# First FFN with products in PSUM, own tokens first at its end, values from two weight matrices, spreading matrices built earlier

### What is the reference?

```python
x = x + 0.5 * ffn(layernorm(x))        # FFN 1, own and prefix tokens
x = x + attention(layernorm(x))
x = x + 0.5 * ffn(layernorm(x))        # FFN 2, own tokens

def ffn(h):                            # 16 experts of width 176, 6 chosen, and 2 shared ones
    scores = sigmoid(h @ gate_weight.T)
    comb = 2.5 * normalised(top 6 of scores, inside the best 2 of 4 groups)
    out = sum_e comb[:, e] * ((silu(h @ G[e].T) * (h @ U[e].T)) @ D[e].T)
    return out + (silu(h @ SG.T) * (h @ SU.T)) @ SD.T

def attention(x):                      # C = 256, 16 heads of 16
    xx = concat([x[1:2], x[:-1]]) - x  # difference to the token before
    r, k, v, g = ((x + xx * tm_m) @ W_m.T for m in "rkvg")     # g through a sigmoid
    # per head: o_t = r_t (S + u k_t v_t);  S = w S + k_t v_t
    return layernorm((o * g) @ Wo.T) * ln_w + ln_b
```

### Which lines change?

Five things are done together. The products of the first FFN go to the PSUM banks T instead of the SBUF tile `inter`, and GpSimd scales the silu of steps 3 and 4 before the product. In the first routing, `product(0)` comes ahead of all routing steps, `piece_low(3)` after the first of them. In the last `down`, the own tokens come first, and VectorE adds, and takes the statistics, one token block after the other. For the values, GpSimd makes two matrices, Wv*tm_v and Wv-Wv*tm_v, and TensorE multiplies them with the token before and the token itself; the mixed inputs of v are gone, and the prefix projection has four products instead of two. Three of the four spreading matrices are made in steps 9 to 11 of the first FFN, and the mixing for r moves behind `v_low`.

```diff
-LATE = (2, 3, 4)
+SPREAD_AT = 9
+LATE = (2,)
...
+        def inter_of(s):
+            if s < STEPS_1:
+                return T[s % 2][:, 0:width(s)]
+            return inter[:, s % NR, 0:width(s)]
...
             for k in range(K):
-                nc.gpsimd.tensor_scalar(v_mixed[:, k, :], aw[:, MIX.index("v"), k, :], par("tm_v", k), None,
+                nc.gpsimd.tensor_scalar(v_last[:, k, :], v_this[:, k, :], par("tm_v", k), None,
                                         ALU.mult).then_inc(v_mixed_done, 1)
+            pool.wait_ge(v_mixed_done, K)
+            nc.gpsimd.tensor_tensor(v_this, v_this, v_last, ALU.subtract).then_inc(v_mixed_done, 1)
...
-            pool.wait_ge(pre_scaled, 2 * K)
-            nc.gpsimd.tensor_tensor(xm["v"][:, :, 0:P], xm["v"][:, :, 0:P], ha[:, :, 1:P + 1],
-                                    ALU.add).then_inc(xm_pre_done, 1)
...
             for s in range(6, STEPS_1):
                 silu(s)
                 it_high(s - 1)
                 for i in pieces_in(s):
                     piece_high(i)
+                if SPREAD_AT <= s < SPREAD_AT + 3:
+                    spread_matrices(s - SPREAD_AT)
             it_high(STEPS_1 - 1)
             load_table(2, ACT.Sqrt)
-            spread_matrices(0)
-            spread_matrices(1)
+            spread_matrices(3)
             norm_root(N_A0)
             norm_root(N_A1)
-            spread_matrices(2)
             wait_all_split(act)
             act.wait_ge(h_turned, 3)
             nc.scalar.copy(ha[:, :, P + 1:SEQ + 1], by_k(half(T[0], 0))).then_inc(ha_done, 1)
-            spread_matrices(3)
             load_table(1, ACT.Exp)
...
-            scale_prefix("v")
...
             piece_low(2)
-            def first_product():
-                product(0)
-                piece_low(3)
-            route(False, first_product, lambda: product(1))
+            product(0)
+            route(False, lambda: piece_low(3), lambda: None, lambda: product(1))
             it_low(0)
             it_low(1)
             piece_low(4)
             product(2)
             piece_low(5)
             piece_low(6)
+            scale_first()
             product(3)
-            scale_first()
             it_low(2)
+            piece_low(7)
             product(4)
-            piece_low(7)
...
-            for t in (PRE, OWN):
+            for t in (OWN, PRE):
                 add_ffn(t, STEPS_1 - 1, x[:, t, :])
-            dve.wait_ge(ffn_added, 2)
-            for t in (OWN, PRE):
-                nc.vector.bn_stats(stats[:, t, :], x[:, t, :]).then_inc(ln_stats, 1)
-            for t in (OWN, PRE):
-                norm_mean(N_A0 + t)
+                dve.wait_ge(ffn_added, t + 1)
+                norm_stats(N_A0 + t, x[:, t, :])
...
             def own_values_project(bank, done):
+                pe.wait_ge(v_mixed_done, K + 1)
                 for c in range(K):
                     for kk in range(K):
-                        nc.tensor.matmul(by_k(half(bank, 0))[:, c, :], aw[:, MIX.index("v"), kk, cols],
-                                         ha[:, kk, P + 1:SEQ + 1], start=(kk == 0), stop=False)
-                    if c == 0:
-                        pe.wait_ge(v_mixed_done, K)
-                        pe.wait_ge(xx_done, 1)
+                        nc.tensor.matmul(by_k(half(bank, 0))[:, c, :], v_this[:, kk, cols],
+                                         ha[:, kk, P + 1:SEQ + 1], start=(c == 0 and kk == 0), stop=False)
+                pe.wait_ge(ha_pre, 1)
+                for c in range(K):
                     for kk in range(K):
-                        mm = nc.tensor.matmul(by_k(half(bank, 0))[:, c, :], v_mixed[:, kk, cols],
-                                              xx[:, kk, P:SEQ], start=False, stop=(kk == K - 1))
+                        mm = nc.tensor.matmul(by_k(half(bank, 0))[:, c, :], v_last[:, kk, cols],
+                                              ha[:, kk, P:SEQ], start=False, stop=(c == K - 1 and kk == K - 1))
...
+            def prefix_values_project(bank, done):
+                for kk in range(K):
+                    nc.tensor.matmul(half(bank, 0), ha[:, kk, 1:P + 1], v_this[:, kk, :], start=(kk == 0), stop=False)
+                for kk in range(K):
+                    mm = nc.tensor.matmul(half(bank, 0), ha[:, kk, 0:P], v_last[:, kk, :], start=False,
+                                          stop=(kk == K - 1))
```

### What did one profiled run look like?

The page is one execution under the profiler, slowest core; times in us unless marked ns, Lnnn a source line. Parts: engine busy times, 40 slices in busy tenths (PEclk is TensorE's granted clock), DMA queues, the critical chain, the costliest instruction groups (busy, mean ns, idle before and its releaser), DMA issues.

```text
span 130.7 us, 2337 instructions; the slowest of 8 cores (129.5 to 130.7 us)
## 1 busy us (share of the span) xinstructions
PE 120.6 (92%) x860; PEld 111.6 (85%) x860; DVE 85.9 (66%) x169; ACT 62.2 (48%) x115; POOL 42.5 (33%) x50
## 2 busy tenths in 40 slices
PE   5969999997999999998988999996879999999992
PEld 5949999996899999998986899884679888888991
DVE  0675999789966696658567699997363674430441
ACT  3545666595446663564398869600017223131220
POOL 4010000556236423433652268968100031232200
PEclk9995999999999999999999999999999999999999
DMA  4999974565687427993000000000000000000001
GB/s 98 179 295 285 337 217 95 124 267 164 168 233 215 131 75 212 223 315 130 0 0 0 0 0 0 5 3 0 0 3 0 5 0 0 0 0 0 5 0 40
DMA packets 4187, 12.50 MB, mean 96 GB/s; under 512 B 592, under 2 KB 1232, under 8 KB 4048
## 3 DMA queue, kind: packets, MB, share of 16 engines
q1 hardware_dynamic: 3888, 12.19, 32.5%
q10 hardware_dynamic: 288, 0.16, 0.4%
HBM read 12.22 MB, written 0.13 MB: 94 GB/s over the span
## 4 chain that ended last, share of the span: by engine, by line
PE 70%; DVE 10%; POOL 7%; DMA 5%; issue 4%; ACT 3%; SPq 0%; DVEq 0%; POOLq 0%; ACTq 0%
PE Y L1025 7%; PE Y L1027 6%; PE Y L1026 6%; PE G L1025 5%; DMA raw<-in_w 5%; PE G L1082 5%; PE G L1026 5%; PE U L1082 4%; PE G L1027 4%; PE U L1025 4%; PE U L1026 4%; PE U L1027 4%; POOL raw L421 4%; DVE w_lo L707 3%; PE G L1086 2%
## 5 line engine op out<-in xcount | busy, mean ns | idle before, releaser
L721 DVE TENSOR_TENSOR inter<-sil,U 128x512 f32<-128x512 f32 (+2 forms) x21 | 13.2, 628 | 20.9 <-POOL sil L385 14.2
L707 DVE TENSOR_TENSOR w_lo<-raw,w_hi 128x1024 fp32r<-128x1024 f32 (+2 forms) x21 | 24.0, 1157 | 1.4 <-ACT w_hi L496 1.3
L503 ACT ACTIVATE sil<-G 128x512 f32<-128x512 f32 (+2 forms) x21 | 11.5, 550 | 25.7 <-PE G L1027 16.4
L1025 PE MATMUL Y<-w_hi,turned_sb 128*128 128x256 f32 x75 | 21.9, 292 | 0.9 <-DVE w_lo L707 0.4
L1026 PE MATMUL Y<-w_hi,turned_sb 128*128 128x256 f32 x75 | 20.9, 279 | 0.0
L1027 PE MATMUL Y<-w_lo,turned_sb 128*128 128x256 f32 x75 | 20.9, 279 | 0.0
L385 POOL TENSOR_TENSOR sil<-sil,cb 128x512 f32<-128x512 f32 (+1 forms) x9 | 13.6, 1515 | 20.8 <-ACT sil L503 20.8
L496 ACT CAST w_hi<-raw 128x1024 fp32r<-128x1024 f32 (+2 forms) x20 | 18.9, 963 | 1.2 <-DMA raw<-in_w 1.1
L1025 PEld LDWEIGHTS Y<-w_hi,turned_sb 128*128 128x128 f32 x75 | 14.2, 189 | 1.9 <-issue 1.0
L1025 PE MATMUL G<-h_hi,w_hi 128*128 128x256 f32 x48 | 14.2, 297 | 0.7 <-DVE w_lo L707 0.7
L385 POOL TENSOR_TENSOR sil<-sil,comb 128x512 f32<-128x512 f32 (+1 forms) x5 | 5.4, 1079 | 27.0 <-DVE comb L822 14.7
(11 more groups left out here) (178 smaller groups left out, 266.4 us busy)
## 6 DMA issues: line engine op xcount, KB each, us to landing
raw<-in_w SPq DMA_DIRECT2D x15, 512.0 KB, 5.1
aw<-in_aw SPq DMA_DIRECT2D x1, 1280.0 KB, 10.7
raw<-in_w SPq DMA_DIRECT2D x3, 384.0 KB, 6.7
raw<-in_w SPq DMA_DIRECT2D x3, 256.0 KB, 4.6
cst<-in_consts SPq DMA_DIRECT2D x1, 514.5 KB, 7.3
x<-in_x ACTq DMA_DIRECT2D x1, 128.0 KB, 3.1
x<-in_x SPq DMA_DIRECT2D x1, 128.0 KB, 2.9
power_t<-in_decay_rows SPq DMA_DIRECT2D x1, 128.0 KB, 7.2
```

The costliest lines, as they stand in the source:

```text
L503: nc.scalar.activation(sil[:, s % SR, 0:n], G[s % 2][:, 0:n], ACT.Silu).then_inc(sil_done, 1)
L707: nc.vector.tensor_tensor(piece(w_lo, i), raw[:, i % RAW, 0:n], piece(w_hi, i).bitcast(F32), ALU.subtract).then_inc(lo_done, 1)
L721: nc.vector.tensor_tensor(inter[:, s % NR, 0:n], sil[:, s % SR, 0:n], U[s % 2][:, 0:n], ALU.mult).then_inc(inter_done, 1)
L1025: nc.tensor.matmul(out, m_h, w_h, start=first, stop=False)
```

### How long did it take before?

| | |
|---|---|
| time, median of 3 runs | 132.66 us (132.63 to 132.72) |
| profiled execution | 132.58 us |
| its span, slowest core | 130.7 us (cores 129.5 to 130.7) |
| busy: PE, DVE, ACT, POOL | 120.6, 85.9, 62.2, 42.5 us |
| chain that ended last | PE 70%, DVE 10%, POOL 7%, DMA 5%, issue 4%, ACT 3% |
| first FFN, attention, second FFN | to about 66.7 us, to about 98 us, to the end |

### What was predicted before the run?

TensorE was taken to bound nearly all of the first FFN, with VectorE's program order making it wait early. 132.66 + 1.5 - 1.2 - 0.3 + 0.3 = 132.96, about 132.95 us; range 131.5 to 133.8.

### What happened to the run time?

Faster: a run takes 1.2% less time than it did.

The changed kernel takes 131.06 us (median of 4 runs), the kernel before 132.64 us beside it; the ratio is 0.988 with a 95% interval of 0.985 to 0.990. The change makes it faster, by about 1.6 us, where 132.95 us was forecast. One of its four runs took 142.59 us, with the cores of one die at a granted clock of 0.82 to 0.87, and the ratios here, and the times of the kernel before among the experiments, leave such runs out. The profiled execution has a span of 129.2 us (cores 128.3 to 129.2), before 130.7 (129.5 to 130.7).

A forecast was written before the change was run, and what follows sets the result against it.

The forecast's parts named there:

- The step that failed: Start of the first FFN: product(0) ahead of the routing waits for U of step 0; TensorE stalls at first down, about +1.5 us.
- The recovery of 1.2 us near 32 us: First FFN: products in PSUM make splits collide less with GpSimd, and the later TensorE meets a caught-up VectorE: -1.2 us.
- the strongest way to the other side: Routing delay hidden or recovered, all 1.3 us of gaps near 32 us gone, attention keeps 0.3: about 131.6 us; faster 0.36.
- the routing delay: First FFN start: routing began at 12.69 us before; behind product(0), everything comes about 1.5 us later.
- ScalarE's chain ahead of v: Attention: one spreading matrix of 0.62 us leaves ScalarE's chain to v_hi, but the prefix difference comes later: -0.3 us.
- The prefix values, four products instead of two: Attention, between spread_v(2) and (3): +1.0 us of TensorE, of which VectorE's scans hide about 0.7: +0.3 us.
- The net of the attention: Attention: -0.3 us from ScalarE's chain, +0.3 us from the prefix values, nothing from own tokens first: 0.0.
- Own tokens first: Last down, own tokens first with interleaved statistics: gives nothing, as the own scale still stands behind the prefix statistics.

### Why the prediction missed

**The direction was wrong: 132.95 us was forecast, 131.06 us measured, outside the range of 131.5 to 133.8.** The main cause of the gain is that, in the first FFN between the first down and the down of step 4, VectorE's splits no longer lose time to GpSimd's multiplies. That stretch fell from 15.43 to 14.06 us, the 1.37 us that are nearly the whole gain. Two kernels with the attention of before divide it: the new order of scaling, pieces and routing with the products left in SBUF, and the same with the products in PSUM.

| us, medians of the 8 cores | before | new order, SBUF | new order, PSUM |
|---|---|---|---|
| lost by splits beside a multiply | 2.54 | 1.60 | 0 |
| VectorE idle in the stretch | 1.11 | 1.43 | 2.18 |
| the stretch | 15.43 | 14.82 | 14.06 |
| time of the kernel | 132.55 | 131.53 | 130.78 |

"Lost" is what the splits took beyond 0.68 us (of a product) and 1.22 us (of a weight piece), their lengths without a multiply beside them. The order brings 0.61 us and the PSUM banks 0.76, and the first two rows add up to about the same (0.6 and 0.85). In the last kernel a product's split ran in the midst of multiplies in 0.68 us; a good part of what it saves is spent waiting 1.19 us for GpSimd's scaled silu. TensorE stood idle 0.90, 0.47 and 0.08 us of the stretch (core 1 of each), so in the last it was the limit again. A third kernel shows the cause without the change: with GpSimd's multiplies of steps 4 and 5 cut to one column of each tile and all else as before, the two splits beside them took 0.69 and 1.22 us instead of 1.79 and 2.31, and the stretch 13.56 us on the two cores whose clock was full in it.

**The step that failed: product(0), put ahead of the routing, waits for U of step 0, makes everything behind it late, and costs 1.5 us as a TensorE stall at the first down.** It measured +0.13 us (from ScalarE's high part of piece 2 to the first down, 10.33 us instead of 10.20). With the new routing order alone the kernel took 132.23 us against 132.55. The prediction took U of step 0 to end near 13.9 us, from the rows of one core. On that core the granted clock was 0.50 of full speed between 10 and 13 us, the 1.2 GHz level; windows of the kernel before, slowest core (the clock is the third number from the end):

```profile
10.00:13.00 3.00, 3.00 (x15) 2.74 (x14) 1.64 (x4) 1.80 (x3) 0.00 (x0) 0.50 0.95 286
13.00:20.00 7.00, 7.00 (x64) 7.00 (x63) 6.62 (x28) 4.52 (x8) 0.00 (x0) 1.00 0.84 263
```

Core 1 of the same execution, at full clock, shows what the other cores do:

```profile
11.52 1.23 DVE L707 TENSOR_TENSOR w_lo<-raw,w_hi 128x1024 fp32r<-128x1024 f32 x1 [1.36 <-ACT w_hi L496]
...
12.08 0.28 PE L1027 MATMUL U<-h_lo,w_hi 128*128 128x256 f32 x1
...
12.66 0.18 DVE L762 SCALAR_TENSOR_TENSOR choice<-T,bias_half 128x32 f32<-128x32 f32 x1
```

U of step 0 ended near 12.4 us while VectorE was still splitting piece 2 until 12.7, for which it had waited 1.36 us. The same work was due on VectorE in either order; there was no idle time for the product to open. Even the slow core's first down was no later than the others' (10.21 us from ScalarE's high part of piece 2, the others 10.19 to 10.20): TensorE had slack there, and VectorE decided. The slow core hid this too: it alone had no TensorE wait before the first down, while the seven others waited 0.9 to 1.6 us for the low part of piece 3. In the new order the wait of 1.2 to 1.5 us stands at the first down itself, where the prediction looked for one, but it took the place of the earlier one. Whether the new order would lose time on a core with the clock at 0.50 in that stretch was not seen.

**The recovery of 1.2 us near 32 us was right in place and in size, and half right in mechanism:** the stretch gained 1.37 us. Splits that meet GpSimd less were named, and the products in PSUM gave 0.76 us that way; the other 0.61 us came from the new order, not from a TensorE that arrives later. The recovery was set down as paying back a stall that did not exist, so it was the gain itself. The case named as the strongest way to the other side had the routing delay hidden, all 1.3 us near 32 us gone and 0.3 us kept in the attention, at about 131.6 us. The first two happened. Its sum was wrong: 132.66 - 1.3 - 0.3 is 131.06 us, and 131.36 with the 0.3 us for the prefix values, so the range began too high. That 131.06 us was measured is luck in part, since the attention lost 0.2 us and 0.35 us came from a place that nobody had named.

**ScalarE's chain ahead of v, made shorter by a spreading matrix built earlier and counted as 0.3 us:** 0.48 us (from the first addition of the FFN to x to v_lo 6.49 us instead of 6.97 on the slowest core).

**The prefix values, four products instead of two, counted as +0.3 us:** about +0.7 us. From v_lo to the gate product 19.53 us instead of 18.83; with two of the four products left out 18.83 again, and 130.22 us in all. The scans hide 0.3 us of the 1.0, not 0.7: VectorE's multiplication by k in batch 4 waited 0.42 us for TensorE. The net of the attention is +0.2 us, not 0.0; the kernel with the attention of before took 130.78 us, no longer than the whole change.

**Own tokens first, forecast to give nothing:** next to nothing. From the first addition to h of the own tokens it takes 2.18 us, before 2.26 (slowest core); from the down of step 4 to that addition 30.39 us, and 30.40 in the kernel with the products in PSUM and the old order of tokens. It was not run alone.

**Not in the prediction: 0.35 us behind the attention.** Before the change VectorE had 0.39 us of idle time after a reciprocal, with nothing to wait for, on all cores. The five kernels with the new routing order do not have it, three without it have. One more VectorE instruction ahead of it did not take it away (133.10 us against 133.19). It is about a fifth of the gain, and why it goes is open.

The Trainium skill has the mechanism in "SBUF — State Buffer", section "SBUF: two separate sides": of a VectorE operation with two SBUF inputs and a GpSimd operation that reads SBUF, the one that starts first holds a shared pair of ports for its whole length and "the other fully blocks". The runs agree: a weight split of 1.22 us beside a multiply took 2.33 us, a multiply of two columns that began 0.17 us after a split took 1.11 us, and the split that has one input in PSUM took 0.68 us in the midst of multiplies.

### What carries over to other kernels?

Where VectorE and GpSimd both work on SBUF tiles, look for the same operation with two lengths: of 1.22 and 2.31 us here, the longer one had waited for the other engine. Putting one of VectorE's two inputs into PSUM took the whole loss from that split (0.68 us instead of 1.17). Another order of the operations took a part of it (1.60 us lost instead of 2.54). Not all of this reached the time, since VectorE then waited up to 1.19 us for GpSimd's results. Before an order is judged from one core's timeline, look at that core's granted clock in that stretch and at a second core: here the slowest core, at 0.50, showed no TensorE wait where the seven others had one. Measure stretches between events of one core rather than absolute times when the first loads land at different moments.

### What did the hardware show unexpectedly?

- A GpSimd multiply of two columns lasted 1.11 us next to a VectorE split of 1.22 us that had begun 0.17 us earlier, and another 0.48 us a little later; the profile counts the wait as busy time of the multiply, not as idle.
- In one run the clock took back a part of a removed stall: with the multiplies cut, TensorE had no wait from 20 to 40 us on core 7 and the granted clock fell to 0.85 in the next 5 us (0.84 to 0.89 on cores 4 to 7); from the down of step 4 to the end of the first FFN it took 31.1 us instead of 30.5, 0.6 of the 1.9 us gained. That the missing waits made the clock fall is not shown: the changed kernel, on another chip and with 0.08 us of idle time, kept a clock of 1.00.
- The first weight piece reached VectorE between 5.3 and 7.2 us after the start, from core to core and run to run, and every later event moved with the pieces.
